# State-space block with routed experts: D times x as a product on PE, the z gate read straight out of PSUM, and row exponentials sent by DMA

## The chip, the core and the metric

The kernel runs on one core of one Trainium2 chip. A core has five engines with an instruction stream each: PE (matrix products into PSUM), DVE (vector), ACT (activation functions), POOL (a second, slower vector engine that doesn't read PSUM) and SP (here only starting DMAs). They wait for one another through semaphores that the kernel sets by hand. The metric is the time of one execution on the device in microseconds (us). All times below are us unless marked ns.

## The reference

The input `u` is 8 x 1024 x 128. Two residual layers follow one another, each on a layer norm of its input and with a layer norm on its output. The second is a mixture of 8 experts with top 2 routing and a shared expert. The first is a Mamba-2 block with 4 heads of 64 channels and 128 states; it is the one that is changed:

```python
zxbcdt = u @ in_proj_w                       # z 256 | xBC 512 | dt 4
xBC = _silu(_causal_conv1d(xBC, conv_w, conv_b))      # 4 taps
dt = softplus(dt + dt_bias); A = -exp(A_log)
y = _ssd(xh, dt, A, Bm, Cm) + D_param[None, None, :, None] * xh
g = y * _silu(z)
g = g * rsqrt(mean(g * g, -1, keepdims=True) + EPS) * norm_w
return g @ out_proj_w
```

With the cumulated sizes `a` (the running sum of `dt * A` inside a tile), `_ssd` adds two parts for each head: inside a tile `(C B^T * exp(a_l - a_s), masked to s <= l) X`, and from the tiles before `C * exp(a_l)` times the state.

## The kernel before

**Tiles.** A sequence of 1024 tokens is 8 tiles of 128 tokens; `T = s * 8 + k` is tile `k` of sequence `s`. Channels lie on the partitions: `xbc` holds x, B and C after the convolution, `zs` the gate silu(z), `gbuf` the output y of the scan. `xbc` and `zs` are held twice, so that sequence `s + 1` is projected while `s` is scanned.

**Steps.** The order of the work is a table, `STEPS`, that each engine walks and of which it does its own part; the semaphores do the rest. One pass of the table is one sequence. `FIRST` is what stands ahead of sequence 0, `LAST` is the scan of sequence 7 with the start of the experts in it, and `PAIR` the experts. The steps that matter here:

- `job k`: PE projects one of six blocks of 128 channels for the next sequence (two products of 512 columns, L1309). Four blocks go to the convolution: ACT writes the last tap (L581), DVE adds the three others (`conv`, L986), ACT does the silu (`silu`, L589). Two blocks are z: ACT writes silu(z) into `zs` (L585). All jobs use the one pair of banks `proj`, so a job waits until the one before has been read: `job 0` to `job 5` form a chain.
- `exp k`: the exponentials of a tile. PE writes two banks: a bank `exp(a_l)` from `first3` and `csr` (L1260), and a bank with `a_l - a_s` plus the mask (L1261, L1262). ACT takes the exponential of both at once (128 x 1024, L570) into `LE`. `exp 8` to `exp 11` are tiles 0 to 3 of the next sequence.
- `chunk k`: PE turns x and B and multiplies B by C (L1269 to L1275); DVE makes `Xdt` (L967) and multiplies the masked exponential by `C B^T` (L974, `m_done`); POOL decays the state (`Sd`, L738), multiplies the row exponential by C (L766, `ch_done`) and makes `Xw` (L773). POOL does these in this order.
- `state k`: PE adds `B Xw` (the new state, L1282) and the two parts of y (L1291, 8 products); DVE adds up the state (`St`, L994), then adds D times x and writes `gbuf` (L1000, `y_done`). The next `state` on PE waits for `y_done`, since `ys_bank` is held once.
- `gate`: DVE multiplies half a sequence of `gbuf` by `zs` (L1008, `g_done`).
- `square`, `sum`, `outproj`, `ms`, `chain`, `newton`, `apply`, `x1`, `back`, `logits`: the two norms of half a sequence. `chain` is the statistics on DVE (L887 to L899; it waits for `msb`, which ACT copies at L601), `newton` are 13 dependent small operations on POOL with four tiles `xn_tile` behind them (L792).

**Loads.** For the exponent products SP loads rows of `a`, split into three bf16 parts, out of a DRAM buffer `cs_rows` into `csr` and `csl` (`load_rows`, half a sequence at a time).

## Time and profile before

| | us |
|---|---|
| median of 3 executions | 620.23 (620.02 to 621.52) |
| profiled execution | 621.33 |
| its span, first to last instruction | 619.1 |
| granted TensorE clock, mean | 0.947 of full speed |

| engine | busy us | share of the span |
|---|---|---|
| PE | 521.0 | 84% |
| DVE | 448.0 | 72% |
| ACT | 385.1 | 62% |
| POOL | 347.8 | 56% |

The span falls into the start (to about 92 us), seven passes of `STEPS`, the pass `LAST` (from 414 us) and the experts (to the end). Busy time is counted where an instruction of the engine is in flight; products on PE overlap, so their mean times are longer than their distances. "Idle before" in a group names what the engine waited for, and what ended the wait.

### The profile page before, as it was taken

What the parts mean: (1) busy time and instruction counts of PE and PEld (TensorE: products, weight loads), DVE (VectorE), ACT (ScalarE), POOL (GpSimd) and SP (SyncE); (2) the same over time, 40 slices, a digit from 0 to 9 for tenths busy, and PEclk for the clock granted to TensorE, in tenths of its full rate; (3) what the DMA queues carried; (4) which work ended last, traced back from release to release, by engine and by line L of the source; (5) the groups of instructions that cost most, each with busy time, mean ns of one, the idle gap of its engine ahead of it and who ended that gap; (6) DMA issues with size and microseconds to landing.
All of it is one profiled execution on the core that took longest, in us unless ns stands there. A gap on an engine that the chain in (4) does not pass through costs nothing.

```text
span 619.1 us, 10825 instructions
## 1 busy us (share of the span) xinstructions
PE 521.0 (84%) x3390; PEld 355.8 (57%) x3390; DVE 448.0 (72%) x1311; ACT 385.1 (62%) x609; POOL 347.8 (56%) x799
## 2 busy tenths in 40 slices
PE   0779357979989889989989989986996899999993
PEld 0558114646656656656656656664774577777773
DVE  5681508769879779779779779778775677777655
ACT  0773546765876876876876876884334565565652
POOL 5852004546656656656656656657866355555443
PEclk9996559989999999999999999997997999999998
DMA  9500000000000000000000000000601667666641
GB/s 249 115 2 7 13 6 2 1 20 3 19 20 3 19 19 4 19 20 3 19 20 3 19 20 3 18 19 3 156 18 40 140 154 173 157 146 146 160 109 51
DMA packets 35971, 32.69 MB, mean 53 GB/s; under 512 B 7131, under 2 KB 25356, under 8 KB 35915
## 3 DMA queue, kind: packets, MB, share of 16 engines
q1 hardware_dynamic: 34667, 31.53, 20.4%
q10 hardware_dynamic: 1248, 0.48, 0.3%
q8 instruction: 27, 0.44, 0.3%
q14 instruction: 29, 0.24, 0.1%
HBM read 23.05 MB, written 4.65 MB: 45 GB/s over the span
## 4 chain that ended last, share of the span: by engine, by line
PE 43%; DVE 25%; POOL 11%; ACT 10%; issue 9%; DMA 2%; SPq 1%; POOLq 0%; DVEq 0%; ACTq 0%
DVE xbc L986 10%; PE proj L1309 8%; PE proj L1363 8%; PE sx_bank L1390 5%; PE ys_bank L1291 4%; PE ys_bank L1390 4%; DVE st L887 3%; DVE LE L974 3%; POOL xn_tile L792 2%; ACT LE L570 2%; DVE Xdt L967 2%; ACT L570 2%; PE ys_bank L1282 1%; PE tail_bank L1247 1%; DVE mv L890 1%
## 5 line engine op out<-in xcount | busy, mean ns | idle before, releaser
L986 DVE SCALAR_TENSOR_TENSOR xbc<-proj,cw,xbc 128x1021 f32<-128x1021 f32 (+2 forms) x90 | 115.0, 1278 | 13.3 <-ACT xbc L581 11.9
L1309 PE MATMUL proj<-xT_all,w_in 128*128 128x512 f32 x180 | 93.5, 644 | 15.8 <-DVE xbc L986 15.2
L773 POOL TENSOR_TENSOR Xw<-Xdt,dec_all 128x256 f32<-128x256 f32 x56 | 34.4, 614 | 125.6 <-DVE Xdt L967 125.6
L570 ACT ACTIVATE LE<-exp_bank 128x1024 f32<-128x1024 f32 x64 | 65.6, 1024 | 23.4 <-PE exp_bank L1262 23.2
L644 ACT ACTIVATE exp_bank<-proj,b 128x512 f32<-128x512 f32 x64 | 42.4, 663 | 48.5 <-PE proj L1363 37.3
L766 POOL TENSOR_TENSOR LE<-LE,xbc 128x512 f32<-128x512 f32 x56 | 71.3, 1273 | 0.0
L1363 PE MATMUL proj<-xT_all,w 128*128 128x512 f32 x128 | 64.0, 599 | 1.8 <-ACT exp_bank L644 1.7
L581 ACT ACTIVATE xbc<-proj,cb,cw 128x1024 f32<-128x1024 f32 x30 | 36.2, 1205 | 39.7 <-PE proj L1309 39.7
L1309 PEld LDWEIGHTS proj<-xT_all,w_in 128*128 128x128 f32 x180 | 32.8, 199 | 45.9 <-issue 24.8
L1291 PE MATMUL ys_bank<-LE,Xdt 128*64 128x128 f32 x512 | 52.6, 290 | 0.3 <-DVE gbuf L1000 0.3
L994 DVE TENSOR_TENSOR St<-ys_bank,Sd 128x256 f32<-128x256 f32 x48 | 20.2, 421 | 42.1 <-PE ys_bank L1291 35.9
L967 DVE TENSOR_TENSOR Xdt<-sx_bank,dt_all 128x256 f32<-128x256 f32 x64 | 26.8, 418 | 29.0 <-PE sx_bank L1271 28.1
L1000 DVE SCALAR_TENSOR_TENSOR gbuf<-xbc,dskip,ys_bank 128x128 f32<-128x128 f32 x128 | 38.2, 340 | 9.2 <-PE ys_bank L1291 9.1
L1291 PE MATMUL ys_bank<-LE,St 128*64 128x128 f32 x448 | 44.4, 277 | 0.0
L974 DVE TENSOR_TENSOR LE<-LE,sx_bank 128x512 f32<-128x512 f32 x64 | 43.3, 677 | 0.0
L1291 PEld LDWEIGHTS ys_bank<-LE,Xdt 128*64 128x64 f32 x512 | 29.1, 138 | 22.7 <-issue 17.4
L1282 PE MATMUL ys_bank<-Xw,Btok 128*128 128x256 f32 x112 | 36.3, 406 | 5.0 <-POOL Xw L773 5.0
L1390 PEld LDWEIGHTS sx_bank<-w,LE 128*128 128x128 f32 x240 | 32.0, 201 | 11.1 <-issue 11.1
L1260 PE MATMUL exp_bank<-csr,first 128*128 128x512 bf16 x64 | 25.4, 397 | 12.3 <-ACT LE L570 6.9
L1390 PE MATMUL sx_bank<-w,LE 128*128 128x128 f32 x240 | 34.9, 291 | 0.1
L738 POOL TENSOR_TENSOR Sd<-St,tot_all 128x256 f32<-128x256 f32 x48 | 29.4, 613 | 9.4 <-DVE St L994 6.2
L1390 PEld LDWEIGHTS ys_bank<-w,xbc 128*128 128x128 f32 x224 | 28.8, 192 | 10.1 <-issue 7.4
(210 smaller groups left out, 1297.5 us busy)
## 6 DMA issues: line engine op xcount, KB each, us to landing
zs<-gates SPq DMA_DIRECT2D x16, 512.0 KB, 5.7
LE<-gates SPq DMA_DIRECT2D x16, 512.0 KB, 6.5
x_all<-in_u SPq DMA_DIRECT2D x16, 256.0 KB, 5.7
x_all<-on SPq DMA_DIRECT2D x16, 256.0 KB, 2.3
out_dram<-LE SPq DMA_DIRECT2D x15, 256.0 KB, 2.4
csl<-cs_rows SPq DMA_DIRECT2D x48, 4.0 KB
w<-in_W SPq DMA_DIRECT2D x2, 256.0 KB
w_in<-in_in_proj_w ACTq DMA_DIRECT2D x1, 386.0 KB, 4.2
```

Of the source, the lines that this page charges most:

```text
L570: nc.scalar.activation(LE[:, k % TPS, :, :], exp_bank[:, :, :], ACT.Exp).then_inc(S["exp_done"], 1)
L644: nc.scalar.activation(hbuf[j % 2], src[:, :], ACT.Gelu, bias=b1[:, j:j + 1]).then_inc(S["gelu_done"], 1)
L766: nc.gpsimd.tensor_tensor(e, e, xbc[:, par, NCONV - 1, tile_of(k)].unsqueeze(1) .to_broadcast([P, H, P]), ALU.mult).then_inc(S["ch_done"], 1)
L967: nc.vector.tensor_tensor(Xdt[:, k % 2, :].rearrange("p (h d) -> p h d", h=H), sx_bank[:, P:P + INTER].rearrange("p (h d) -> p h d", h=H), ...
L974: nc.vector.tensor_tensor(m, m, sx_bank[:, 0:P].unsqueeze(1).to_broadcast([P, H, P]), ALU.mult).then_inc(S["m_done"], 1)
L986: nc.vector.scalar_tensor_tensor(y, seq_cols[pair_of(s, JOBS.index(c))][:, 0:SEQ - late], cw[:, c, i:i + 1], y, ALU.mult, ALU.add).then_in ...
L1000: last = nc.vector.scalar_tensor_tensor(gbuf[:, c, tile_of(k)], xbc[:, par, c, tile_of(k)], dskip[:, c:c + 1], ys_bank[:, c * P:(c + 1) * ...
L1282: mm(ys_bank[:, INTER:2 * INTER], Btok[:, k % 2, :], Xw[:, k % 2, :], start=True, stop=True)
L1291: last = mm(ys_bank[a * HD:(a + 1) * HD, c * P:(c + 1) * P], lhs, LE[:, k, 1 - part, h * P:(h + 1) * P], start=(part == 0), stop=(part == ...
L1309: last = mm(seq_pair[pair_of(s, k)][:, m, :], w_in[:, col:col + P], xT_all[:, at:at + MW], start=True, stop=True)
L1363: last = mm(bank[:, :], w1[:, j * P:(j + 1) * P], src, start=True, stop=True)
L1390: mm(o, hg[q][j][:, tile_of(t)], w2[:, j, :], start=(j == 0), stop=False)
```

## The change

1. **D times x on PE.** A weight `skip` (identity times D, one 128 x 128 block for each half of the channels) is made once on POOL. In `state`, PE multiplies x by it into the same bank before the two parts of y are added.
2. **Gate out of PSUM.** DVE multiplies `ys_bank` by `zs` directly into `gbuf`, tile by tile. The step `gate` and the semaphore `g_done` are gone; who waited for them waits for `y_done`.
3. **Row exponentials by DMA.** `exp(a_l)` of all tiles is taken once at the start (`e_first`), written to a DRAM buffer `e_rows`, and `load_e` sends each half sequence of it to all 128 partitions of `LE` (1 MB; 768 KB for the first half). PE's first exponent product is gone, ACT's exponential has 512 columns in place of 1024, and a tile uses one of the two banks of `exp_bank`, alternating.
4. **Mask inside the product.** The rows 15 to 127 of `csl` and `csr`, zeros until now, hold the triangle and the mask, so the exponent product masks all but the first 14 columns of each head; the mask product has 4 x 14 columns in place of 4 x 128. The clearing of `csl`, `csr` and `first3` is gone, nine transfers (one of the triangle, eight of the mask) are added at the start.
5. **Order.** The table `STEPS` is another one; `LAST` only loses its two `gate` steps.

```diff
+            ('chunk', 5), ('square', 0), ('back', 0), ('sum', 0), ('conv', 6), ('conv', 7), ('state', 4), ('conv', 8),
+            ('exp', 9), ('outproj', 0), ('ms', 0), ('job', 3), ('chain', 0),
...
-            sp.wait_ge(S["consts_cast"], 1)
+            sp.wait_ge(S["consts_cast"], 3)
...
+            sp.dma_start(csl[NSIZE:P, :, :], trib[NSIZE:P, :].unsqueeze(1).to_broadcast([P - NSIZE, TPS, P])
+                         ).then_inc(S["fixed_in"], 16)
+            for j in range(TPS):
+                sp.dma_start(csr[NSIZE:P, j, :].rearrange("p (h l) -> p h l", h=H),
+                             maskb[NSIZE:P, :].unsqueeze(1).to_broadcast([P - NSIZE, H, P])).then_inc(S["fixed_in"], 16)
...
+            sp.wait_ge(S["pre_exp"], 6)
+            sp.dma_start(e_rows[0, :].rearrange("(a r l) -> r a l", a=2, l=P),
+                         e_first.rearrange("p (a l) -> p a l", a=2)).then_inc(S["e_out"], 16)
...
+            def load_e(s, half):
+
+                HT = TPS // 2
+                lo = 1 - half
+                at = (s * TPS + half * HT + lo) * (H * P)
+                src = e_rows[:, at:at + (HT - lo) * H * P].rearrange("o (t n) -> o t n", n=H * P)
+                sp.dma_start(LE[:, half * HT + lo:(half + 1) * HT, 0, :], src.to_broadcast([P, HT - lo, H * P])
+                             ).then_inc(e_in[half], 16)
...
+                    elif what == "state" and proj and k % (TPS // 2) == TPS // 2 - 1:
+                        half = k // (TPS // 2)
+                        sp.wait_ge(S["c_done"], s * TPS + k + 1)
+                        sp.wait_ge(e_in[half], (s + 1) * 16)
+                        load_e(s + 1, half)
...
+                if k == 4:
+                    act.wait_ge(S["pre_dve"], 14)
+                    nc.scalar.activation(e_first, tail_bank[:, 0:TN], ACT.Exp).then_inc(S["pre_exp"], 1)
...
-                        nc.scalar.activation(LE[:, k % TPS, :, :], exp_bank[:, :, :], ACT.Exp).then_inc(S["exp_done"], 1)
+                        nc.scalar.activation(LE[:, k % TPS, 1, :], exp_bank[:, k % 2, :], ACT.Exp).then_inc(S["exp_done"], 1)
...
-                            pool.wait_ge(S["exp_done"], T + 1)
+                            half = k // (TPS // 2)
+                            if k == 1 or k == TPS // 2:
+                                pool.wait_ge(e_in[half], (s + 1) * 16)
...
-                        for c in range(2):
-                            last = nc.vector.scalar_tensor_tensor(
-                                gbuf[:, c, tile_of(k)], xbc[:, par, c, tile_of(k)], dskip[:, c:c + 1],
-                                ys_bank[:, c * P:(c + 1) * P], ALU.mult, ALU.add)
-                        last.then_inc(S["y_done"], 1)
-                    elif what == "gate":
                         if k == 0:
                             dve.wait_ge(S["z_done"], (s + 1) * (NJOB - NCONV))
-                        dve.wait_ge(S["y_done"], s * TPS + (k + 1) * MT)
-                        nc.vector.tensor_tensor(gbuf[:, :, half_of(k)], gbuf[:, :, half_of(k)],
-                                                zs[:, par, :, half_of(k)], ALU.mult).then_inc(S["g_done"], 1)
+                        nc.vector.tensor_tensor(gbuf[:, :, tile_of(k)], ys_bank[:, 0:INTER].rearrange("p (c l) -> p c l", c=2),
+                                                zs[:, par, :, tile_of(k)], ALU.mult).then_inc(S["y_done"], 1)
...
-                        wait(pe, "exp_done", T)
-                        mm(exp_bank[:, 0, :], first3[:, :], csr[:, j, :], start=True, stop=True)
-                        mm(exp_bank[:, 1, :], csl[:, j, :], csr[:, j, :], start=True, stop=False)
-                        mm(exp_bank[:, 1, :].rearrange("p (h l) -> p h l", h=H), identb[:, :],
-                           maskb[:, :].unsqueeze(1).to_broadcast([P, H, P]),
+                        wait(pe, "exp_done", T - 1)
+                        mm(exp_bank[:, k % 2, :], csl[:, j, :], csr[:, j, :], start=True, stop=False)
+                        mm(exp_bank[:, k % 2, :].rearrange("p (h l) -> p h l", h=H)[:, :, 0:NSIZE - 1], identb[:, :],
+                           maskb[:, 0:NSIZE - 1].unsqueeze(1).to_broadcast([P, H, NSIZE - 1]),
                            start=False, stop=True).then_inc(S["de_done"], 1)
...
                         for c in range(2):
+                            mm(ys_bank[:, c * P:(c + 1) * P], skip[:, c, :], xbc[:, par, c, tile_of(k)], start=True, stop=False)
...
-                                              LE[:, k, 1 - part, h * P:(h + 1) * P], start=(part == 0),
+                                              LE[:, k, 1 - part, h * P:(h + 1) * P], start=False,
```

How the order moves, first on DVE, in the second half of sequence 1, from chunk 5 to chunk 6 (`xbc<-proj` are the taps `conv 6` to `conv 8`, `st` to `mhalf` is `chain 0`). Before:

```order
L967 TENSOR_TENSOR Xdt<-sx_bank,dt_all 128x256
L974 TENSOR_TENSOR LE<-LE,sx_bank 128x512
L986 SCALAR_TENSOR_TENSOR xbc<-proj,cw,xbc 128x1023
L994 TENSOR_TENSOR St<-ys_bank,Sd 128x256
L1000 SCALAR_TENSOR_TENSOR gbuf<-xbc,dskip,ys_bank 128x128 x2
L887 BN_STATS st<-tail_bank 128x6 x4
```

The same place now:

```order
L1005 TENSOR_TENSOR Xdt<-sx_bank,dt_all 128x256
L1012 TENSOR_TENSOR LE<-LE,sx_bank 128x512
L1024 SCALAR_TENSOR_TENSOR xbc<-proj,cw,xbc 128x1021
L1024 SCALAR_TENSOR_TENSOR xbc<-proj,cw,xbc 128x1022
L1032 TENSOR_TENSOR St<-ys_bank,Sd 128x256
L1039 TENSOR_TENSOR gbuf<-ys_bank,zs 128x2x128
L1024 SCALAR_TENSOR_TENSOR xbc<-proj,cw,xbc 128x1023
L925 BN_STATS st<-tail_bank 128x6 x4
```

Before, taps 6 and 7 stood between chunks 4 and 5; now all three stand between chunk 5 and the chain, with state 4 among them, and the two operations on `gbuf` are one.

ACT in the same half, from the square of the first half of the sequence to the copy `msb` and the activation behind it. Before:

```order
L595 ACTIVATE sq<-gbuf 128x1024 [waits ms_done,g_done]
L574 ACTIVATE Btok<-bt_bank 128x128 [waits c_done,bt_done]
L589 ACT_TABLE_LOAD
L589 ACTIVATE xbc<-xbc 128x1024 [waits taps]
L570 ACT_TABLE_LOAD [waits c_done]
L570 ACTIVATE LE<-exp_bank 128x1024 [waits de_done]
L601 ACTIVATE msb<-bt_bank 128x4 [waits chained,ms_done]
```

And now:

```order
L632 ACTIVATE sq<-gbuf 128x1024 [waits ms_done,y_done]
L652 ACTIVATE xT_all<-tail_bank 128x512 [waits tr_done]
L607 ACT_TABLE_LOAD [waits c_done]
L607 ACTIVATE LE<-exp_bank 128x512 [waits de_done]
L638 ACTIVATE msb<-bt_bank 128x4 [waits chained,ms_done]
```

The silu of the convolution has left this place with its table load, and the evacuation of `back 0` has come into it.

PE at a `state` of a tile after the first, before and now:

```order
L1282 MATMUL ys_bank<-Xw,Btok 128x256
L1291 MATMUL ys_bank<-LE,Xdt 64x128 x2
L1291 MATMUL ys_bank<-LE,St 64x128 x2
L1291 MATMUL ys_bank<-LE,Xdt 64x128 x2
L1291 MATMUL ys_bank<-LE,St 64x128 x2
```

```order
L1312 MATMUL ys_bank<-Xw,Btok 128x256
L1317 MATMUL ys_bank<-xbc,skip 128x128
L1322 MATMUL ys_bank<-LE,Xdt 64x128 x2
L1322 MATMUL ys_bank<-LE,St 64x128 x2
L1317 MATMUL ys_bank<-xbc,skip 128x128
L1322 MATMUL ys_bank<-LE,Xdt 64x128 x2
L1322 MATMUL ys_bank<-LE,St 64x128 x2
```

The two products of D and x stand behind the waits of the state, each ahead of the four products of its half.

## Rows read from the trace of the kernel before

**Rows 1.** Busy us per stretch: length, PE, PEld, DVE, ACT, POOL, clock, DMA.

```profile
136.00:182.30 46.30, 41.55 (x295) 27.62 (x294) 38.77 (x100) 34.13 (x47) 29.90 (x58) 1.00 0.04 14
```

**Rows 2.** Groups by line, 130 to 330 us: busy us, mean ns, idle before.

```profile
L570 ACT ACTIVATE LE<-exp_bank 128x1024 f32<-128x1024 f32 x34 | 34.8, 1024 | 8.7 <-PE exp_bank L1262 8.6
...
L570 ACT ACT_TABLE_LOAD x13 | 16.7, 1283 | 0.2
...
L1260 PE MATMUL exp_bank<-csr,first 128*128 128x512 bf16 x34 | 13.0, 383 | 1.5 <-ACT LE L570 1.1
...
L1271 PEld LDWEIGHTS sx_bank<-xbc 128*128 128x128 f32 x70 | 10.6, 191 | 0.0
```

**Rows 3.** Timeline of sequence 2, first part: start us, length us, instruction.

```profile
182.00 1.96 PE L1309 MATMUL proj<-xT_all,w_in 128*128 128x512 f32 x4
...
184.02 0.39 PE L1271 MATMUL sx_bank<-xbc 128*128 128x128 f32 x2
...
184.44 0.42 DVE L967 TENSOR_TENSOR Xdt<-sx_bank,dt_all 128x256 f32<-128x256 f32 x1 [1.37 <-PE sx_bank L1271]
...
195.02 0.20 POOL L814 TENSOR_TENSOR pn_a<-nt_y 128x8 f32<-128x8 f32 x1 [3.18 <-DVE mhalf L899]
...
202.05 0.62 POOL L773 TENSOR_TENSOR Xw<-Xdt,dec_all 128x256 f32<-128x256 f32 x1
...
204.44 1.98 PE L1309 MATMUL proj<-xT_all,w_in 128*128 128x512 f32 x4
```

**Rows 4.** Timeline of sequence 1, second part, from job 2 to state 7.

```profile
158.10 1.99 PE L1309 MATMUL proj<-xT_all,w_in 128*128 128x512 f32 x4
...
160.56 0.42 DVE L967 TENSOR_TENSOR Xdt<-sx_bank,dt_all 128x256 f32<-128x256 f32 x1
...
161.07 0.62 POOL L773 TENSOR_TENSOR Xw<-Xdt,dec_all 128x256 f32<-128x256 f32 x1 [2.93 <-DVE Xdt L967]
...
161.50 2.59 DVE L986 SCALAR_TENSOR_TENSOR xbc<-proj,cw,xbc 128x1021 f32<-128x1021 f32 x2
...
167.07 0.88 DVE L887 BATCH_NORM_STATS2 st<-tail_bank 128x6 f32<-128x128 f32 x4
...
169.54 0.17 ACT L601 ACTIVATE msb<-bt_bank 128x4 f32<-128x4 f32 x1
...
170.56 0.42 DVE L967 TENSOR_TENSOR Xdt<-sx_bank,dt_all 128x256 f32<-128x256 f32 x1
...
171.50 3.90 DVE L986 SCALAR_TENSOR_TENSOR xbc<-proj,cw,xbc 128x1021 f32<-128x1021 f32 x3
...
175.46 1.98 PE L1309 MATMUL proj<-xT_all,w_in 128*128 128x512 f32 x4 [1.05 <-DVE xbc L986]
...
178.94 0.42 DVE L994 TENSOR_TENSOR St<-ys_bank,Sd 128x256 f32<-128x256 f32 x1 [1.77 <-PE ys_bank L1291]
179.29 0.59 DVE L1000 SCALAR_TENSOR_TENSOR gbuf<-xbc,dskip,ys_bank 128x128 f32<-128x128 f32 x2
```

**Rows 5.** Timeline of the last sequence: the gate of its first half.

```profile
440.32 1.21 DVE L1008 TENSOR_TENSOR gbuf<-gbuf,zs 128x1024 f32<-128x1024 f32 x1
```

**Rows 6.** Timeline of sequence 0: jobs 2 and 5.

```profile
111.15 1.99 PE L1309 MATMUL proj<-xT_all,w_in 128*128 128x512 f32 x4
...
128.50 2.39 PE L1309 MATMUL proj<-xT_all,w_in 128*128 128x512 f32 x4 [2.55 <-DVE xbc L986]
```

**Rows 7.** Timeline of the start, 48 to 89 us.

```profile
48.45 6.11 SPq L428 DMA_DIRECT2D csr<-LE  x8
...
76.70 2.94 ACT L589 ACTIVATE xbc<-xbc 128x1024 f32<-128x1024 f32 x3
77.45 0.26 SPq L442 DMA_DIRECT2D csr<-cs_rows  x1
...
80.36 0.58 PE L1260 MATMUL exp_bank<-csr,first 128*128 128x512 bf16 x1 [4.61 <-DMA csl<-cs_rows]
...
88.06 0.61 PE L1260 MATMUL exp_bank<-csr,first 128*128 128x512 bf16 x1 [1.12 <-ACT LE L570]
```

## Prediction before the result

> **What bounds the kernel now.** I read the busy shares by stage first. Seven sequences follow one another at 46.3 us each, and in each of them PE is busy for 41.6 us, DVE for 38.8, ACT for 34.1, POOL for 29.9 [rows 1]. The reader is to see that no engine is full: PE leaves 4.7 us. So the period is set by a ring of hand-overs, and the change must be costed on that ring, not on sums of busy time. Next come the groups by line, for prices [rows 2], then the timeline of two sequences, in which I follow the ring from PE product to PE product [rows 3, 4]:
>
> - a: DVE takes chunk 0 at 184.44; POOL starts the Newton steps at 195.02. 10.58 us.
> - b: POOL works through Newton, the four xn tiles and chunk 3's Sd, LE and Xw, until 202.67. 7.65 us.
> - c: PE does state 3, and job 2 starts at 204.44. 1.77 us.
> - d: job 2 to job 5, read one sequence earlier, from 158.10 to 175.46. 17.36 us.
> - e: job 5 to the next job 0 (175.46 to 182.00): state 6, DVE's evacuation, state 7, logits. 6.54 us.
> - f: job 0 to chunk 0 on DVE (182.00 to 184.44). 2.44 us.
>
> The six add up to 46.34, the measured period. The new order keeps every one of these hand-overs: state 3 needs Xw of tile 3, which stands on POOL behind Newton; job 5 needs the last convolution tap; state 7 needs state 6's evacuation; chunk 0 stands behind job 0 on PE.
>
> **Prices.** Chunks, taps and stores in one row partly overlap, so I take distances between starts. A chunk on DVE costs 0.94 (170.56 to 171.50). Two taps in a row cost 2.51 (2.59 less the 0.08 by which the next one starts early), one 1.20, three up to PE's start 3.96 [rows 4]. St costs 0.35 before gbuf starts; the two gbuf operations last 0.59 together. The product D times x is not in the trace in this place, but B times C of the same shape is: two records last 0.39 where one lasts 0.275, so a record costs 0.11, a product 0.22, a tile's two products 0.44 [rows 3]. Bounds: nothing, where they fill a wait of PE, and 1.2 if each of their four weight loads of 0.191 stood open [rows 2]. The new gate is one operation of 256 columns out of PSUM, like St: 0.42 long, 0.35 until the next one starts; bounds 0.33 and 0.59 (the old pair).
>
> **PE.** Per tile it loses the first exponent product (0.383 alone [rows 2], 0.22 without the tail of 0.275 - 0.11 that overlaps the next) and nearly all of the mask product, 56 of 512 columns being left, and gains 0.44. The mask product is of the same shape as the first, so 56 of its 512 columns can't cost less than 0.22 / 9 and I leave it 0.10, as for any record of a full weight load: -0.12. Sum over a tile 0.44 - 0.22 - 0.12 = +0.1, 0.8 per sequence. What counts is where: the exponent products stand in places where PE waits anyway, the new ones inside `state`, three of which lie on the ring (3, 6 and 7).
>
> **DVE and ACT.** DVE loses per sequence eight gbuf pairs and two gates of 1.21 [rows 5], and gains eight operations of 0.42. ACT's exponential halves (1.02 now [rows 2], about 0.6 for 512 columns), and the new order has four table loads of 1.28 per sequence where six stand now. That is some 5.5 us of ACT's 34.1.
>
> **The ring after.**
> - a: chunk 0, taps 0 and 1, chunk 1, tap 2, state 0, the statistics chain, then chunk 2, whose Xw POOL must do before Newton. 0.94 + 2.51 + 0.94 + 1.20 + 0.70 + 3.32 + 1.13 = 10.74, so +0.16. The chain is 3.49 from 167.07 to 170.56 less 0.17 of waiting for msb. The 1.13 is 0.51 from the start of Xdt to that of Xw, and 0.62 for Xw.
> - b: unchanged.
> - c: +0.44, the two products in state 3.
> - d: job 2 to Xdt 2.46, chunk 0.94, two taps 2.51, state 4 0.70, tap 1.20, chain 3.32, chunk 0.94, three taps 3.96 = 16.03, so -1.33. In the trace of before DVE waits here for msb, which ACT copies only at 169.54 [rows 4], behind two table loads and an exponential; in the new order one table load stands between job 2 and msb. PE's own work between jobs 2 and 3 (job, chunk, back, state, exponent, outproj, ms) is 1.7 + 0.4 + 0.4 + 1.8 + 0.3 + 1.8 + 1.0 = 7.4, plus about 0.5 for a copy of ACT that outproj waits for. That is level with DVE's 7.8, so about 1 us of lateness is covered before tap 9 feels it.
> - e: state 6 +0.44, state 7 +0.44, evacuation 0.42 in place of 0.59: +0.71.
> - f: unchanged.
>
> The sum is -0.02 per sequence: what DVE and ACT give back in d is spent by the new products in c and e. For sequences 1 to 6 I take -0.3 in all.
>
> **Sequence 0** has no chain of a previous half, so DVE bounds d more plainly: 111.15 to 128.50 is 17.35 [rows 6]. Without the statistics of `on` (0.88 for four, 0.3 for their aggregates) the new d is 16.03 - 1.2 = 14.8, so -2.5; c and e cost about +0.6 of it. -1.9.
>
> **The start.** The first exponent product starts 2.91 after the first row load is issued (77.45 to 80.36); then PE and ACT take turns on one bank, 2.57 a tile (80.36 to 88.06 for three) [rows 7]. With a bank for each of two tiles they overlap, at ACT's 0.6 to 0.7 a tile. But the rows are loaded later: the exponential of the cumulated sizes stands on ACT behind two silus, with a table load of 1.28 of its own, and ends near 80.4 (two of the three silus that begin at 76.70 [rows 7], then 1.28 and about 0.4); its way out to DRAM takes about 2.2, so loading starts near 82.7 and the first product near 85.6. Four tiles at 0.65 bring PE to job 0 near 88.3 in place of 89.5. -1.2, bounds -3 and +3. The nine added transfers of triangle and mask are hidden: eight issues took 6.11 from 48.45 [rows 7], so nine more are issued by 63, and the first load of rows stands at 77.45. The broadcast of the first half (768 KB) has until about 93; in later sequences it has over 20 us. The cleared memory that goes from POOL was waited for by nobody.
>
> **The last sequence.** States 5 to 7 stand in a row on PE (+1.3); the last gate of 1.21 and 0.2 of evacuation go behind it; the gate of the first half at 440.32 goes too [rows 5], but POOL's sum behind it waits for POOL's own work. -0.5, bounds -2 and +1.5. From 465 on nothing is changed.
>
> Total: -1.2 - 1.9 - 0.3 - 0.5 = -3.9. The profiled execution took 621.33 for a span of 619.1, the median is 620.23, 1.1 lower. So 617.4 against the profiled one, **616.3** against the median.
>
> One page goes against this. The Trainium skill, "TensorE: Matmul & The Clock Gate", section on the mechanism of packing, says that a weight load overlaps with products in flight only where their row groups differ; all of ours use all rows. By it each new product would cost its weight loads too, and the time would be that of rival 4. The trace does not agree: two records of a full product start 0.11 apart with loads of 0.191 between them.
>
> **Rivals.**
> 1. The new products cost nothing on the ring, because state 3, 6 or 7 waits for something else while they run. Against: in e PE starts state 7 right behind the evacuation. Then -1.1 in six sequences, 6.6 us more: 609.7.
> 2. No gain at the start and in sequence 0, because the row exponential comes late or its broadcast is waited for by POOL in chunk 1: +3 or so, 619.3. For: the 5 us by which loading is later leave 1 us.
> 3. Slower: d keeps its 17.36. PE reaches job 3 late, since outproj waits for ACT's copy, ms for POOL's sum (x1 now stands ahead of chunk 4 there), and taps 9 to 11 start late. It decides once job 3 starts more than 1 us behind tap 8. Then +1.33 in six sequences: 616.3 + 8.0 = 624.3. For: PE's 7.9 is level with DVE's 7.8.
> 4. Weight loads open: 0.76 more in each of three states, 2.3 per sequence, 16 in all: 632.
>
> **Chances.** Forecast 0.42, own range 612 to 618.3; rival 1 0.17; rival 2 0.21; rival 3 0.17; rival 4 0.03. A change under 0.3% can't be told from none here: 618.4 to 622.1. Faster is forecast and rival 1, with a little of rival 2: 0.61. Same is the rest of rival 2 and the mild half of rival 3: 0.22. Slower: 0.17. The range for 8 in 10 is 608.5 to 624: it leaves out rival 4 and the ends of 1 and 3.
>
> **What would show it.** Period: the distance between the sequences' job 0 is 46.0 to 46.5; 45.2 speaks for rival 1, above 47 for rival 3. Job 2 to job 5 is 16.0 if DVE runs without a gap from chunk 5 to tap 11; if DVE waits there for PE or msb, rival 3. State 7 starts 0.9 behind the end of state 6, and job 0 7.2 behind job 5. Four table loads per sequence. At the start, the first exponent product at 85 to 86 and chunk 0 on DVE at 91.5 to 92.5; POOL waiting for a DMA in chunk 1 is rival 2. I am wrong altogether if new spacings of the D products are above 0.15, or if a hand-over that isn't in a to f ends last.

## The result, and the profile after

| | before | after |
|---|---|---|
| median | 620.23 (619.56 to 621.52, 5 executions) | 674.06 (672.29 to 674.97, 5 executions) |
| profiled execution | 621.33 | 673.08 |
| its span | 619.1 | 671.2 |
| PE, DVE, ACT, POOL busy | 521.0, 448.0, 385.1, 347.8 | 543.4, 417.8, 341.8, 345.4 |
| DMA packets | 35971 | 48196 |

The ratio is 1.085 (95% interval 1.082 to 1.088): slower, where 616.3 was forecast with a range up to 624. DVE and ACT did lose the work that they were to lose. The busy shares of the page say at once that something else happened: every engine has a hole at the same place.

Rows of section 2 of the page of after (40 slices of 16.8 us; share in tenths; the last row is what the DMA engines moved):

```profile
PE   0895300389899999999999999997899699999994
...
DVE  6664200177568676875975885786466377777755
ACT  0865600254665575565666646565223365555552
POOL 3851000055486385584665765864755735555543
DMA  9300000401210210211112012102140456666561
GB/s 253 83 1 16 19 18 18 139 2 47 81 65 3 81 65 1 82 65 35 48 62 82 4 62 81 40 27 79 44 103 17 101 126 158 152 155 152 129 158 47
```

Slices 6 and 7 (84 to 117 us) are all but empty on all four engines, and the DMA engines move 18 GB/s there. The timeline of SP over the same time says what everybody waits for; its columns are start us, length us, instruction (the length of a DMA instruction is how long SP needs to issue it, not how long it travels):

```profile
49.67 6.12 SPq L434 DMA_DIRECT2D csr<-LE  x8
55.82 0.80 SPq L435 DMA_DIRECT2D csl<-LE  x1
56.66 0.68 SPq L437 DMA_DIRECT2D csl<-LE  x1
57.39 56.95 SPq L440 DMA_DIRECT2D csr<-maskb  x8
114.38 7.36 SPq L444 DMA_DIRECT2D cs_rows<-LE  x3
121.78 0.47 SPq L447 DMA_DIRECT2D e_rows<-LE  x1
123.79 0.27 SPq L457 DMA_DIRECT2D csr<-cs_rows  x1
...
126.50 0.59 PE L1291 MATMUL exp_bank<-csr,csl 128*128 128x512 bf16 x1 [52.66 <-DMA csl<-cs_rows]
...
132.38 0.42 DVE L1005 TENSOR_TENSOR Xdt<-sx_bank,dt_all 128x256 f32<-128x256 f32 x1 [59.09 <-PE sx_bank L1301]
```

The eight transfers of the mask hold SP for 56.95 us; the sizes `cs_rows`, which every scan needs, stand behind them on SP. In the chain of waits the eight are pieces of 12.28 (the first, behind the triangle) and 6.25 to 6.42 (the others). [Rows 7] had 6.11 for eight issues just ahead of that place; the first row load has gone from 77.45 to 123.79.

To place the rest I take the start of DVE's mask product of tile 0 in each pass (0.34 behind the `Xdt` of the prediction, 0.40 in sequence 0) as a mark. "Last" runs from there to the end of the span.

| from mark to mark | before | after | difference |
|---|---|---|---|
| start, to sequence 0 | 93.68 | 132.78 | +39.10 |
| sequence 0 | 44.76 | 44.38 | -0.38 |
| sequences 1 to 5, each | 46.34 | 47.30 | +0.96, five times +4.8 |
| sequence 6 | 44.87 | 45.53 | +0.66 |
| last | 204.07 | 212.05 | +7.98 |

They add up to 52.1, the growth of the span. So there are three things to explain: 39 us at the start, 1 us a sequence, and 8 us in the last.

### The profile page after: what moved, and what is told of

It reads as the page before. It is cut to its first block, busy times and chain, and to the rows that moved or that the text cites. A ratio compares the mean times of both kernels' runs of the same rounds, so it can differ in the third digit from the quotient of the medians.

```text
span 671.2 us, 11105 instructions
## 1 busy us (share of the span) xinstructions
PE 543.4 (81%) x3582; PEld 387.6 (58%) x3582; DVE 417.8 (62%) x1231; ACT 341.8 (51%) x598; POOL 345.4 (51%) x798
## 2 busy tenths in 40 slices
DMA packets 48196, 48.67 MB, mean 73 GB/s; under 512 B 11932, under 2 KB 30413, under 8 KB 48140
## 4 chain that ended last, share of the span: by engine, by line
PE 59%; DVE 18%; SPq 11%; issue 4%; POOL 4%; ACT 3%; DMA 1%; POOLq 0%; DVEq 0%; ACTq 0%
PE proj L1340 11%; SPq L440 8%; PE ys_bank L1322 8%; PE proj L1394 8%; DVE xbc L1024 8%; PE ys_bank L1317 5%; PE sx_bank L1421 5%; PE ys_bank L1421 4%; PE ys_bank L1312 3%; DVE st L925 2%; DVE LE L1012 2%; PE tail_bank L1351 2%; PE sx_bank L1301 2%; PE bt_bank L1377 2%; PE exp_bank L1291 1%
## 5 line engine op out<-in xcount | busy, mean ns | idle before, releaser
L607 ACT ACTIVATE LE<-exp_bank 128x512 f32<-128x512 f32 x64 | 35.6, 597 | 63.9 <-PE exp_bank L1292 63.0
L1291 PE MATMUL exp_bank<-csr,csl 128*128 128x512 bf16 x64 | 22.1, 395 | 56.6 <-DMA csl<-cs_rows 52.7
L1317 PE MATMUL ys_bank<-xbc,skip 128*128 128x128 f32 x256 | 57.3, 306 | 2.5 <-DVE gbuf L1039 2.5
L1322 PE MATMUL ys_bank<-LE,Xdt 128*64 128x128 f32 x512 | 56.7, 300 | 0.0
L1317 PEld LDWEIGHTS ys_bank<-xbc,skip 128*128 128x128 f32 x256 | 43.5, 192 | 18.4 <-issue 11.1
L1291 PEld LDWEIGHTS exp_bank<-csr,csl 128*128 128x128 bf16 x64 | 6.3, 98 | 66.7 <-issue 63.0
L1039 DVE TENSOR_TENSOR gbuf<-ys_bank,zs 128x256 f32<-128x256 f32 x64 | 26.6, 415 | 16.3 <-PE ys_bank L1322 16.3
```

Of the source, the lines that this page charges most:

```text
L1317: mm(ys_bank[:, c * P:(c + 1) * P], skip[:, c, :], xbc[:, par, c, tile_of(k)], start=True, stop=False)
L1322: last = mm(ys_bank[a * HD:(a + 1) * HD, c * P:(c + 1) * P], lhs, LE[:, k, 1 - part, h * P:(h + 1) * P], start=False, stop=(part == 1 or n ...
```

## The experiments

All kernels were timed beside the kernel before; its median was 620.26 to 621.43 in the four batches. A time stands beside the ratio to it (95% interval). Between kernels of different batches the ratios are the better measure; a period, read from one trace, repeats from sequence to sequence to 0.03 in most traces.

### The start: three cuts of the same rows

The transfers of triangle and mask go from and to partitions 15 to 127, 113 of them, in rows of 256 bytes. `split112` changes nothing but the cut:

```diff
-            sp.dma_start(csl[NSIZE:P, :, :], trib[NSIZE:P, :]...)
-            for j in range(TPS):
-                sp.dma_start(csr[NSIZE:P, j, :]..., maskb[NSIZE:P, :]...)
+            for a, b in ((16, P), (NSIZE, 16)):
+                sp.dma_start(csl[a:b, :, :], trib[a:b, :]...)
+            for j in range(TPS):
+                sp.dma_start(csr[16:P, j, :]..., maskb[16:P, :]...)
+            sp.dma_start(csr[NSIZE:16, :, :]..., maskb[NSIZE:16, :]...)
```

> The changed kernel with the 113 rows of triangle and mask (partitions 15 to 127) sent as 112 rows (16 to 127) and one row (15); number of rows of 256 bytes and everything else as in the changed kernel. Theory A (a transfer over 113 partitions, a number that 16, 8, 4 and 2 do not divide, is carried by one of the 16 DMA engines, and its 452 rows take 6.25 us there, the spacing of the mask issues): with 112 rows each issue takes about 1 us or less, chunk 0 starts on VectorE at 92 to 96 instead of 132.38, time 631 to 638. Rival B (rows of 256 bytes, or the repeated source row, cost that much on whatever engines): issues stay near 6.25, time 670 to 677.

Measured: 630.93, ratio 1.0169 (1.0152 to 1.0186), a little below the stretch of theory A; chunk 0 starts at 90.17. Its SP timeline:

```profile
57.62 5.40 SPq L441 DMA_DIRECT2D csr<-maskb  x8
63.06 0.63 SPq L443 DMA_DIRECT2D csr<-maskb  x1
74.89 1.44 SPq L447 DMA_DIRECT2D cs_rows<-LE  x3
...
81.97 0.26 SPq L460 DMA_DIRECT2D csr<-cs_rows  x1
```

Eight issues take 5.40 in place of 56.95, `cs_rows` waits for its data and no longer for SP, and the mark of sequence 0 stands at 90.58. 43 us come back for one row sent by itself, and rival B (rows or a repeated source cost that much on any engines) falls: the number of rows is the same.

`split111` puts the cut one row lower (17 to 127, and 15 with 16), to see whether "113" is an odd case or a law:

> The 112+1 kernel with the cut one row lower: triangle and mask sent as 111 rows (17 to 127) and two rows (15, 16). If a transfer is carried by as many engines as the largest divisor of its partition count up to 16 (112 by 16, 111 by 3, 113 by 1): 444 rows on 3 engines at 13.8 ns a row are 2.0 us per mask issue, eight of them 16 or so (5.40 with 112 rows, 56.95 with 113), and they still end before the sizes are ready, so the time is that of the 112+1 kernel within 3 us, 629 to 634. If any odd count falls back to one engine: issues of 6.2, time 668 to 675. If all engines carry 111 rows: eight issues in 5.4.

```profile
62.32 15.05 SPq L441 DMA_DIRECT2D csr<-maskb  x8
...
79.33 1.47 SPq L447 DMA_DIRECT2D cs_rows<-LE  x3
```

Measured: 634.75 (two executions, 632.35 and 637.16), ratio 1.0224 (1.0174 to 1.0275), just above the stretch expected. Once the first two have gone out quickly, an issue takes 1.96 to 2.11 (2.0 was expected), with one of 2.45 among them: a third of the 6.25 to 6.42. The reckoning of rows by engines holds for 113, 111 and 112 partitions. The queue is not what made this kernel slower than `split112`: its mark of sequence 0 stands at 92.58, 2.0 later, but the first row load waits for `e_rows`, issued at 81.94 behind ACT's exponential (80.08 in `split112`), and ACT was already 1.5 later ahead of that (`dec_all` at 74.02 for 72.51). Two executions don't settle a difference of this size.

The Trainium skill, "DMA: Bandwidth & Descriptors", section on why a DMA increments its semaphore by 16 and not by 1, has this rule: the number of engines is the largest one up to 16 that divides the slowest dimension of both sides, so 113 partitions go by one. The three traces agree: 6.3, 2.0 and 0.68 us an issue. The last is not a sixteenth of 6.3; it is about what SP needed for the triangle too, with nothing of its kind queued ahead (0.68). By two windows of the traces about one engine in 16 was at work in after (a share of 0.08), and most in `split112` (0.72). The columns are the stretch, its length, the busy time of PE, PEld, DVE, ACT and POOL, the granted clock, the DMA share and GB/s. First after, then `split112`:

```profile
57.00:115.00 58.00, 8.59 (x25) 5.77 (x25) 9.31 (x18) 15.54 (x18) 0.00 (x0) 0.53 0.08 18
```

```profile
57.00:63.00 6.00, 4.77 (x23) 4.68 (x23) 0.85 (x2) 0.76 (x2) 0.00 (x0) 0.50 0.72 152
```

`wide1k` keeps 113 partitions and makes the rows four times as long:

```diff
+            sp.wait_ge(S["fixed_in"], 16 * (TPS + 3))
+            for j in range(1, TPS):
+                sp.dma_start(csr[NSIZE:P, j, :], csr[NSIZE:P, 0, :]).then_inc(S["fixed_in"], 16)
```

> The changed kernel with 113 partitions kept, but only the first tile's mask filled from the 256-byte rows; the other seven are copied from it in rows of 1024 bytes (113 rows a transfer instead of 452, same bytes), behind one wait for it. If the price is one of rows on one engine (13.8 ns each by 6.25 us over 452): issues of 1.6 us, the start 30 us shorter, time 640 to 648. If it is one of bytes on one engine (113 KB in 6.25 us): issues stay near 6, time 672 to 680. If it is neither (rival B: the repeated source row of the mask), the seven fall under 1 us: 636 to 644.

```profile
78.19 26.48 SPq L443 DMA_DIRECT2D csr<-csr  x7
```

The seven issues are not alike. In the chain of waits (start, length, what) the first two are quick, the five behind them take 4.70 to 5.22:

```profile
78.89 0.99 SPq L443
...
79.92 5.08 SPq L443
...
85.04 4.79 SPq L443
```

Measured: 667.25, ratio 1.0757 (1.0712 to 1.0803), which is none of the three cases, though nearest to that of bytes. 113 rows of 1024 bytes take 4.92 in the mean of those five, 43.5 ns a row; 452 of 256 bytes take 6.25 to 6.42, about 14 ns a row. An estimate from these two points: some 4 ns a row and some 10 ns for each 256 bytes. So rows four times as long save only about a quarter of the time. The seven issues take 26.5 where seven of the mask took 44.6; of these 18.1, 8.2 are lost again in the wait for the first mask, which this form needs (69.96 to 78.19). Even in long rows one engine moves 23 GB/s (window 80 to 104), so the remedy is the number of engines.

### The period: what the D products cost

`noskip` is `split112` without them (nothing adds D times x anywhere):

```diff
-                            mm(ys_bank[:, c * P:(c + 1) * P], skip[:, c, :], xbc[:, par, c, tile_of(k)], start=True, stop=False)
...
-                                              LE[:, k, 1 - part, h * P:(h + 1) * P], start=False,
+                                              LE[:, k, 1 - part, h * P:(h + 1) * P], start=(part == 0),
```

> The 112+1 kernel with the D times x products left out, D times x being added nowhere. Theory P (the period's +0.96 and the last sequence's +8 are the products' own time on TensorE, 0.64 us a tile where they stand between the products of a state, against 0.44 in the prediction): 10 to 16 less than the 112+1 kernel, 617 to 624, period 45.0 to 46.3. Rival Q (the order of the steps, the split exponentials and their table loads, or the row transfers make the period): under 4 less, 628 to 635, period stays over 46.8.

Measured: 608.47, ratio 0.9804 (0.9774 to 0.9834), period 44.74. The products cost 22.5, more than expected: 2.57 in each of the five middle periods, 2.2 in sequence 0 and in sequence 6, 4.3 in the last. All other parts together are a gain of 1.60 a sequence, and the products turn it into the loss of 0.96. The timeline of PE in state 7, with the `logits` products behind it, shows how. After:

```profile
218.75 0.49 PE L1317 MATMUL ys_bank<-xbc,skip 128*128 128x128 f32 x2 [0.27 <-DVE gbuf L1039]
219.16 0.44 PE L1322 MATMUL ys_bank<-LE,Xdt 128*64 128x128 f32 x4
219.43 0.39 PE L1322 MATMUL ys_bank<-LE,St 128*64 128x128 f32 x4
219.75 0.49 PE L1317 MATMUL ys_bank<-xbc,skip 128*128 128x128 f32 x2
220.17 0.44 PE L1322 MATMUL ys_bank<-LE,Xdt 128*64 128x128 f32 x4
220.44 0.39 PE L1322 MATMUL ys_bank<-LE,St 128*64 128x128 f32 x4
220.76 1.06 PE L1377 MATMUL bt_bank<-w_gate,xT_all 128*128 128x8 f32 x8
```

`noskip`:

```profile
172.99 0.44 PE L1324 MATMUL ys_bank<-LE,Xdt 128*64 128x128 f32 x4 [0.27 <-DVE gbuf L1042]
173.26 0.39 PE L1324 MATMUL ys_bank<-LE,St 128*64 128x128 f32 x4
173.47 0.39 PE L1324 MATMUL ys_bank<-LE,Xdt 128*64 128x128 f32 x4
173.69 0.39 PE L1324 MATMUL ys_bank<-LE,St 128*64 128x128 f32 x4
174.01 1.06 PE L1379 MATMUL bt_bank<-w_gate,xT_all 128*128 128x8 f32 x8
```

From the first product of the state to the `logits` it is 2.01 after and 1.02 without. A state's two D products cost 0.99. The reader should look at distances between starts, since lengths overlap: a D product stands 0.42 ahead of the next group (219.75 to 220.17) where 0.22 was put for it, and a group of `St` in front of it has grown from 0.21 to 0.32. The price sits inside the product as well: its two records last 0.49 together where one lasts 0.28, so they start 0.21 apart, against 0.11 for the records of [rows 3]. In `split112` 73 of the 128 D products have this 0.21, among them all 65 that follow a state product; 54 of the other 55, with 0.11, follow the product of `Xw` and `Btok`, which has 128 columns too. The D products use weights of 128 columns (128*128), the state products weights of 64 (128*64), of which two start within 0.01 of each other (219.16 and 219.17). So the price seems to lie in each change from one shape to the other. If that is the cause, D products in the shape of their neighbours should be cheap. `skip64`:

```diff
-                            mm(ys_bank[:, c * P:(c + 1) * P], skip[:, c, :], xbc[:, par, c, tile_of(k)], start=True, stop=False)
+                            for a in range(2):
+                                h = 2 * c + a
+                                mm(ys_bank[a * HD:(a + 1) * HD, c * P:(c + 1) * P], skip[:, c, a * HD:(a + 1) * HD],
+                                   xbc[:, par, c, tile_of(k)], start=True, stop=False)
```

> The 112+1 kernel with each D times x product (128 columns of weights) given as two of 64 columns, one for each half of the output's partitions, like the state products that follow them. Theory S (in states 6 and 7 of the 112+1 kernel a tile's D products cost 0.9 to 1.0 us of TensorE, 173.72 to 175.63 against 171.04 to 172.06 without them, of which only 0.44 is their own and the rest a drain and an open weight load at each change between a whole-array product and 64-column ones): a tile pays 0.4 to 0.55, the period falls from 47.32 to 46.1 to 46.6, time 621 to 626. Rival (the price is one of streaming 128 columns per record, and twice the records cost twice): period 47.3 or more, 631 to 645.

Its state 7:

```profile
173.48 0.44 PE L1322 MATMUL ys_bank<-xbc,skip 128*64 128x128 f32 x4 [0.27 <-DVE gbuf L1042]
173.75 0.39 PE L1328 MATMUL ys_bank<-LE,Xdt 128*64 128x128 f32 x4
173.96 0.39 PE L1328 MATMUL ys_bank<-LE,St 128*64 128x128 f32 x4
174.18 0.39 PE L1322 MATMUL ys_bank<-xbc,skip 128*64 128x128 f32 x4
174.40 0.39 PE L1328 MATMUL ys_bank<-LE,Xdt 128*64 128x128 f32 x4
174.62 0.39 PE L1328 MATMUL ys_bank<-LE,St 128*64 128x128 f32 x4
174.94 1.06 PE L1383 MATMUL bt_bank<-w_gate,xT_all 128*128 128x8 f32 x8
```

Measured: 619.43, ratio 0.9973 (0.9957 to 0.9990), period 46.02. The same arithmetic in twice as many records is 11.5 faster (2.0% by the ratios); the state takes 1.46, so the D part is 0.44, and every group stands 0.22 behind the one before. Time and period are a little better than expected. That the change of shape costs is shown; whether it is the weight load or the emptying of the array that takes the time isn't.

`dve_skip` is `noskip` with D times x on DVE again, two operations a tile and the gate, now from SBUF, behind them:

```diff
+                        for c in range(2):
+                            nc.vector.scalar_tensor_tensor(
+                                gbuf[:, c, tile_of(k)], xbc[:, par, c, tile_of(k)], dskip[:, c:c + 1],
+                                ys_bank[:, c * P:(c + 1) * P], ALU.mult, ALU.add).then_inc(S["skipped"], 1)
...
-                        nc.vector.tensor_tensor(gbuf[:, :, tile_of(k)], ys_bank[:, 0:INTER].rearrange("p (c l) -> p c l", c=2),
+                        nc.vector.tensor_tensor(gbuf[:, :, tile_of(k)], gbuf[:, :, tile_of(k)],
```

> The 112+1 kernel with D times x back on VectorE (two operations of 0.30 us a tile, as before the change, then the gate product of 0.42 a tile); no D products on TensorE. Theory P: VectorE's 0.6 us a tile stands where the products' 0.64 stood only in part, since VectorE waits for TensorE's product in most tiles: 3 to 10 less than the 112+1 kernel, 623 to 631. Rival Q: within 3 of the 112+1 kernel, or slower.

Measured: 636.86, ratio 1.0250 (1.0216 to 1.0284): slower than `split112`, as rival Q had it and against theory P. Three of the periods from mark to mark are 46.91 to 46.94, the three others 51.63, 49.96 and 49.73. In each of the long ones a gate operation of 0.43 us took 4.02 or 4.03. Timeline of DVE and POOL there:

```profile
244.98 4.03 DVE L1047 TENSOR_TENSOR gbuf<-gbuf,zs 128x256 f32<-128x256 f32 x1
...
245.09 0.62 POOL L814 TENSOR_TENSOR Xw<-Xdt,dec_all 128x256 f32<-128x256 f32 x1
...
245.66 1.27 POOL L840 TENSOR_TENSOR on<-on,x_all 128x512 f32<-128x512 f32 x1
...
247.45 1.27 POOL L807 TENSOR_TENSOR LE<-LE,xbc 128x512 f32<-128x512 f32 x1
```

The operation ends at 249.01, 0.3 behind the end of POOL's unbroken row of operations (248.72). The Trainium skill, "SBUF — State Buffer", section on the two separate sides of SBUF, says that a DVE operation with two SBUF inputs and a POOL operation that reads SBUF shut each other out of a shared pair of ports for a whole instruction. The trace agrees that they shut each other out: in all three cases the gate began while POOL ran, and ended behind POOL's row. But the wait went through five POOL operations in a row and not through one. So this kernel compares two things at once, and says less of where D belongs than it was meant to. Its undisturbed periods, 46.91, are still 0.9 longer than those of `skip64`.

### The order, and the mask

`oldorder` is `split112` with the `STEPS` table of before, less its `gate` steps:

> The 112+1 kernel with the order of the steps of the kernel before (its gate steps left out). If the new order is what took job 2 to job 5 from 17.36 to 15.98: that stretch goes back to 17 or more, the period to 48.0 to 48.8, time 636 to 642. Rival (VectorE's cheaper gate did it, whatever the order): period 47.0 to 47.6, time 628 to 633.

Measured: 634.58, ratio 1.0213 (1.0190 to 1.0236), period 47.96. That lies between the two cases. The new order is worth 0.65 a sequence: 0.92 between job 2 and job 5 (16.90 for 15.98), less 0.27 that it loses between job 0 and job 2. Since that stretch goes back only to 16.90 and not to 17.36, half a microsecond of what I had put down to the order belongs to the cheaper gate or the shorter exponentials; no run parts these two.

`fullmask` takes the nine transfers out and gives the mask its own product of 512 columns again:

```diff
-                        mm(exp_bank[:, k % 2, :].rearrange("p (h l) -> p h l", h=H)[:, :, 0:NSIZE - 1], identb[:, :],
-                           maskb[:, 0:NSIZE - 1].unsqueeze(1).to_broadcast([P, H, NSIZE - 1]),
+                        mm(exp_bank[:, k % 2, :].rearrange("p (h l) -> p h l", h=H), identb[:, :],
+                           maskb[:, :].unsqueeze(1).to_broadcast([P, H, P]),
```

> The changed kernel with the mask taken out of the product again: rows 15 to 127 of both operands cleared by GpSimd instead of filled by nine transfers, and the mask as its own product of 512 columns. All else as changed, D products of 128 columns. The start is free of the transfers, as in the 112+1 kernel; TensorE has some 0.2 us a tile more. If these fill waits of TensorE: 630 to 632.5, period 47.3; if TensorE is now the bound: up to 1.6 a sequence more, 633 to 643, period 47.6 to 48.9.

Measured: 634.47, ratio 1.0199 (1.0171 to 1.0227), period 47.60, the mark of sequence 0 at 92.66. That is the second case, at its lower end. So the mask inside the product, once its transfers are spread, is worth 0.29 a sequence. For the whole kernel the medians say 3.5 and the ratios 0.3%, with intervals that overlap; of the 2.1 between the marks (92.66 for 90.58) 1.3 was there already at ACT's exponential of the sizes (80.97 for 79.67), ahead of the first exponent product. As the change sends it, it costs 39.6 (674.06 less 634.47).

### The last sequence

In the last sequence of after, `scored`, the exponential of the routing, has a table load in front of it behind chunk 0:

```profile
458.81 0.42 DVE L1005 TENSOR_TENSOR Xdt<-sx_bank,dt_all 128x256 f32<-128x256 f32 x1 [1.05 <-PE sx_bank L1301]
...
459.23 1.28 ACT L662 ACT_TABLE_LOAD   x1
460.52 0.52 ACT L662 ACTIVATE scored<-logits 128x384 f32<-128x384 f32 x1
...
461.48 2.55 DVE L1080 RECIPROCAL scored<-scored 128x384 f32<-128x384 f32 x1
```

Before, an exponential of tile 3 came last on ACT in a pass and had the table loaded 2.9 ahead of chunk 0 (411.82 against 414.67). `lateexp` is `skip64` with `('exp', 11)` moved from chunk 6 to behind the two silus of chunk 7.

> The kernel with 64-column D products, and with the last exponent of a sequence (tile 3 of the next) moved behind the two silus, as it stood before the change. Theory L (in the last sequence a table load of 1.28 us stands ahead of the routing's exponential, because silus came last on ScalarE): that load leaves, the reciprocal starts 1.2 to 1.4 earlier behind chunk 0, the period is unchanged, 1 to 2.5 less than with 64-column products alone. Rival: the load is hidden there, or its like appears elsewhere: within 0.6.

Measured: 620.68, ratio 0.9986 (0.9971 to 1.0001), 1.25 slower than `skip64` by the medians, with intervals that overlap. The theory falls: the load did not leave, it only moved in front of exp 11, which itself came late (load at 406.84, `scored` at 409.41 behind a chunk 0 at 407.85), so the reciprocal gained 0.16; and the period grew by 0.23 (46.25 for 46.02).

### A better version

State 3 lies on the ring, and its first product waits for POOL's `Xw`, though only the next state needs what it makes. `xwlast` is `skip64` with that product at the end of each state, and the D products of the first channels ahead of the wait for DVE's mask product. `beforexw` is the kernel before with only the first of the two. The part that both have:

```diff
-                        if k < TPS - 1:
-                            pe.wait_ge(S["btok_done"], T + 1)
-                            pe.wait_ge(S["xw_done"], s * (TPS - 1) + k + 1)
-                            mm(ys_bank[:, INTER:2 * INTER], Btok[:, k % 2, :], Xw[:, k % 2, :], start=True, stop=True)
...
+                        if k < TPS - 1:
+                            pe.wait_ge(S["btok_done"], T + 1)
+                            pe.wait_ge(S["xw_done"], s * (TPS - 1) + k + 1)
+                            last = mm(ys_bank[:, INTER:2 * INTER], Btok[:, k % 2, :], Xw[:, k % 2, :], start=True, stop=True)
                         last.then_inc(S["c_done"], 1)
```

> The kernel with 64-column D products, and inside each state the D products of the first channel group moved ahead of the wait for VectorE's mask product, the states' own product of Btok and Xw moved to the end of the state. Theory R (state 3 waits for GpSimd's Xw before all of its products, and they stand on the ring behind it): 1.0 to 1.3 less in each sequence, period 44.7 to 45.1, time 610 to 614. Rival (another wait, for the mask product or the previous state, ends last in state 3 just behind Xw): period 45.6 to 46.0, 617 to 620.

> The kernel before this one in this call, with the last exponent of a sequence moved behind the two silus as well. Where the exponent stood behind them alone, the period grew by 0.23 and the last sequence gained 1.2 up to the first expert and lost it later. Theory: the same here, so 0 to 2 more than without the move. Rival (with another place bounding the ring the move is free and the table load saved is kept): 1 to 1.5 less.

> The kernel before, with only the state's own product of Btok and Xw moved to the end of the state. It tells how much of the 1.1% by which the last form of the changed kernel beat the kernel before belongs to that move. Theory R (state 3 waits for GpSimd's Xw ahead of its other products, on the ring): the other products of state 3, 0.9 us, leave the ring, period 45.4 to 45.7 from 46.34, time 614 to 617. Rival (in the order before, another wait ends last): period 46.2 or more, 619 to 621.

| kernel | time | ratio to before | period |
|---|---|---|---|
| `xwlast` | 614.34 | 0.9894 (0.9866 to 0.9923) | 45.24 |
| `xwlate` | 614.12 | 0.9896 (0.9870 to 0.9922) | 45.48 |
| `beforexw` | 617.47 | 0.9940 (0.9918 to 0.9962) | 45.84 |

State 3 in `xwlast` (PE and POOL):

```profile
150.58 0.44 PE L1313 MATMUL ys_bank<-xbc,skip 128*64 128x128 f32 x4
150.83 0.62 POOL L814 TENSOR_TENSOR Xw<-Xdt,dec_all 128x256 f32<-128x256 f32 x1
150.98 0.44 PE L1324 MATMUL ys_bank<-LE,Xdt 128*64 128x128 f32 x4
...
152.22 0.70 PE L1330 MATMUL ys_bank<-Xw,Btok 128*128 128x256 f32 x2
...
152.75 0.59 PE L1346 MATMUL proj<-xT_all,w_in 128*128 128x512 f32 x1
```

PE works while POOL still makes `Xw`, and job 2 starts 1.30 behind its end; in `skip64` it was 2.21. `xwlast` is 1.1% faster than before. It missed its expectation a little: 0.78 a sequence where 1.0 to 1.3 was expected, and 614.34 for 614 at most. So did `beforexw`: 0.50 a sequence, 617.47 for 617 at most. About half of the 1.1% belongs to the move alone. The rest, 0.5%, is what the change under study adds to it once its two faults are mended and the D products of the first channels stand ahead of the wait. Without the move of `Xw` the mended change is `skip64`, 0.3% faster than before. `xwlate`, which adds the moved exponent to `xwlast`, can't be told from `xwlast`: 0.24 more a sequence, taken back in the last (207.47 for 209.13).

## Why the prediction was wrong

By the prediction's own terms, each in the rows that it named. The stretches of the ring, in us, in the middle periods (a, b, c and f together run from job 0 to job 2):

| | a, b, c, f | d | e | sum |
|---|---|---|---|---|
| before | 22.44 | 17.36 | 6.54 | 46.34 |
| forecast | 23.04 | 16.03 | 7.25 | 46.32 |
| after | 23.32 | 15.98 | 8.01 | 47.31 |
| `noskip` | 22.52 | 15.99 | 6.23 | 44.74 |
| `skip64` | 22.93 | 15.98 | 7.11 | 46.02 |

- **The start failed, and it decides the case.** The step was "The nine added transfers of triangle and mask are hidden: eight issues took 6.11 from 48.45 [rows 7], so nine more are issued by 63". The eight of [rows 7] move 12 rows each. I carried their price per issue over to transfers with 452 rows, and did not ask how many engines carry them. In place of 0.76 an issue the runs showed 6.25 to 6.42, and the first load of rows at 123.79 in place of the 77.45 that the step names. Issued by 63 is what `split112` shows (the eighth of the mask ends at 63.02), with 16 engines; with one it was 114.34. The bounds of -3 and +3 were drawn around the wait for data and not around SP's queue, so the range could not hold it.
- **The rest of the start** came out better than forecast once the transfers are spread: the mark goes from 93.68 to 90.58, -3.1, with -1.2 forecast. The path was as forecast: the row load waits for ACT's exponential of the sizes, which ends at 80.05 (forecast 80.4), and the first exponent product starts at 84.90 (85.6). Four tiles then take 2.28 up to job 0, which starts at 87.18 (88.3); before it was 89.32.
- **The D products were mis-sized.** The term was 0.44 a tile, from the distance of two records of equal shape [rows 3], with 1.2 as the upper bound. In state 7 it measured 0.99, and 0.44 in the shape of `skip64`. The bound held it; the value that I chose did not. The prediction named a sign of being wrong altogether, new spacings above 0.15 between the records of a D product, and it came: 0.21 in 73 of 128. The price appears where the forecast put it, in c and e: with `noskip` as the base 0.80 from job 0 to job 2 (forecast 0.44) and 1.78 in e (0.88), together 2.57 a sequence. Without the D products the ring is as forecast: 44.74 where the terms leave 45.00. Rival 1, D products at no cost on the ring, falls with that.
- **d was right**, to 0.05 (15.98 for 16.03), and the four table loads a sequence are there. Rival 3, a late job 3, didn't come. But of the 1.38 gained the order alone accounts for 0.92 (`oldorder`), not all. Nor did rival 2 come: in chunk 1 of `split112` POOL multiplies the row exponential at 91.25, right behind `Xw`, and waits for no DMA.
- **Sequence 0** gave -0.4 between marks where -1.9 was forecast, and this is the same term again. Without the D products it gave -2.54 (42.22 in `noskip`; the forecast had -2.5 ahead of them); they took 2.17 where 0.6 was put.
- **The last sequence** was forecast at -0.5 and cost +8.0. Of it 4.3 are the D products (`split112` less `noskip`, 211.34 and 207.03), where 1.3 was forecast. A further 3.0 are there without them (`noskip`, 207.03 for 204.07). The step that failed is "From 465 on nothing is changed": this pass has the routing in it, and what comes late there stays late. In `noskip` DVE's mask product of tile 1 stands 6.30 behind the mark where it stood 5.01 behind it before: that is the table load of 1.28 [the row at 459.23], passed on through the reciprocal. At tile 3 it is 20.60 for 17.25, and between 10 and 20 us behind the mark PE was granted 0.50 in `noskip`, the lower of its two levels (1.2 GHz), and 0.66 before. How the 3.0 divide stays open. The clock alone does not explain it: in the 10 us that begin some 19 behind the mark, after was granted 0.83 and before 1.00, but `lateexp` had 1.00 there as well and its last part still took 208.94, where `skip64` took 208.49. And `lateexp`, which was to prove the table load, only moved it.
- **The rule on packing** of the Trainium skill, "TensorE: Matmul & The Clock Gate", section on the mechanism of packing, was set aside too quickly. It says that weight loads overlap with products only between different row groups. The traces don't agree for products of one shape: they run 0.11 a record in spite of it, and `skip64`'s halves, which share all rows, 0.22 for four. But from equal shapes one can't conclude, as I did, that a mixed row costs the same. Rival 4, at 632, is near `split112`'s 630.93 by luck: it had 2.3 a sequence more than the forecast and the runs showed 1.25 (2.57 less 1.32), the remainder being the last sequence.

With the transfers alone mended the kernel is 1.7% slower than before. The forecast and its range up to 624 would have missed that as well, by the D products and by the last sequence.

## What to carry to other kernels

Count a DMA by its rows and by the engines that carry them, not by the price of another issue in the same queue: a partition count of 113 put all of it on one, and SP stood still with all that was queued behind. Cut the range at a multiple of 16 and send the odd row by itself. And give an added product the shape of its neighbours on PE before costing it; its price is the distance between starts in a mixed row, which no trace of equal shapes shows.

## What the runs showed of the hardware

- The length of a DMA's issue on SP is not fixed: 0.68 when little was queued, and 6.25 to 6.42 when the ones before had 452 rows each on one engine. The triangle (904 rows) was itself issued in 0.68; it was the next issue that took 12.28.
- One DMA engine took about 14 ns for a row of 256 bytes (452 in 6.25 to 6.42) and 43.5 ns for one of 1024 (113 in 4.92), between places of SBUF.
- A product of 128 columns of weights between pairs of 64 cost 0.5 in state 7 (0.99 for two), and its two records started 0.21 apart; as two of 64 columns it cost 0.22.
- A DVE operation of 0.43 with both inputs in SBUF took 4.03 while POOL ran without a break. The gate that reads PSUM, in after, has no such case: its 64 operations last 0.41 to 0.43.
